# Attention scores as products with penalty and maximum rows, values in column groups, and the second expert product in plain fp32

## The chip, the core and the metric

The kernel runs on one core of one Trainium2 chip. The metric is device time in microseconds (us) for one launch. Five engines work side by side, each through its own list of instructions, and semaphores order them: TensorE (PE; its weight loads are shown as PEld), VectorE (DVE), ScalarE (ACT), GpSimd (POOL) and SyncE (SP), which here only issues transfers. TensorE writes to the eight banks of PSUM, from which DVE and ACT read; POOL reads and writes SBUF alone.

## The reference, cut to what matters

Tokens `x` are 2 rows of 2048 symbols out of 64. The first layer adds to each symbol's embedding 1.5 times the embedding of the nearest end symbol to its right (none, the first, or the second). So a position has one of 3 states and one of 64 symbols: 192 classes for each row of the batch, and all positions of a class have one and the same result. Both kernels compute 2 x 192 = 384 class rows, in three tiles of 128, and only at the end spread them over the 4096 positions.

```python
# attention, 8 heads of width 16; Q and K are one number per head and position
A = -(Q[:, :, :, None] - K[:, :, None, :]) ** 2
P = jax.nn.softmax(A / d ** 0.5, axis=-1)
O = jnp.einsum('bhts,bhse->bhte', P, V)          # then head_result @ Wm + input1
# 8 experts of 128 -> 512 -> 128, top 2 by logits, gates a softmax over the two
hid = jax.nn.gelu(jnp.einsum('nd,edf->nef', hf, W1) + b1, approximate=False)
expert_stack = jnp.einsum('nef,efd->ned', hid, W2) + b2
mixed = jnp.sum(gathered * gates_flat[:, :, None], axis=1)
return x + mixed
```

Over classes the softmax needs each class's number of positions as a weight, and classes that do not occur have to be left out. Before each block a layer norm stands inside another one, so that two roots are taken of one variance.

## The kernel before, in words

The order of the work is written out by hand: each engine has a block with its own list, in which loops and `wait_ge` on semaphores say what follows what. Nothing is reordered by a scheduler.

**Front (to L1087).** DVE finds the states and codes (L635 to L706), TensorE gathers the embeddings (L1035), counts the classes with 32 small bf16 products (L1041), turns the normed rows (L1046) and makes key and query numbers (L1052, L1059). POOL makes constants first and then the root of the variance (L447).

**Attention (L1087 to L1141).** A unit is one pair of heads of one tile, 12 in all. For a unit TensorE spreads the keys over the partitions (`keys`, L1087), ACT squares the difference to the query twice, once for each head (`squares`, L533), DVE finds the smallest (`nearest`, L812), ACT takes two exponentials (`exps`, L541), TensorE turns the result (`turn_probs`, L1100), ACT or DVE copies it to SBUF (`take`, L549, L821), and TensorE multiplies it with the counted values (`weighted`, L1120, L1123). DVE divides (`normalise_heads`, L829, L832), TensorE turns the heads back (L1134) and multiplies by `Wm` (L1141); the residual, two roots, a norm, a turn and the router follow (L842 to L867, L1147, L1151).

**Experts (L1194 to L1208).** fp32 numbers are split in two fp32r halves, high and low. Each of the 12 x 8 first products and 12 x 8 second products has 384 moving columns: high x high, high x low and low x high for each of the four quarters of 512 (`up`, L1194 to L1196; `down`, L1206 to L1208). ACT takes the gelu (L598), POOL makes the high half of it (L495), DVE the low half (`low_half`, L960), and only then may `down` begin on that quarter. The second product comes out with its 128 outputs on partitions, so gates have to be spread over partitions (L1218, L588); DVE weighs (L970), POOL adds up (L486).

**End.** TensorE turns and adds the last sums (L1268 to L1274), DVE splits the table in two halves (L1009, L1011), and 64 products with one-hot matrices (L1291) spread the class rows over all positions; ACT and DVE add the halves (L612, L1015) and SP stores.

Of the kernel before, what the change touches and what calls it, by code (L numbers as in the profile page):

```python
# [7 lines left out]
F32 = mybir.dt.float32  # L27
# [15 lines left out]
HA = HD + 1  # L43
LOW = 32
KR = LOW + B * H
# [5 lines left out]
PAIRS = H // 2  # L51
ABSENT = 1e18
BANK = 512
UNITS = NT * PAIRS
GR = LOW + E
# [3 lines left out]
def build(nc, x, weight, end_ids, columns, wv, wm, b_r, w1, ffn_columns, w2, out):  # L59
    ctx = ExitStack()  # L60
    with ctx:
# [3 lines left out]
        def sem(name):  # L65
# [8 lines left out]

# [3 lines left out]
        wv_diag = sb("wv_diag", [P, D])  # L78
        wm_sb = sb("wm_sb", [P, D])
        br_row = sb("br_row", [P, E])  # L80

        ffn_cols = sb("ffn_cols", [P, 2 * E + E * FT])
        wr_t, b2_col = ffn_cols[:, 0:E], ffn_cols[:, E:2 * E]
        b1_col = ffn_cols[:, 2 * E:].rearrange("p (e t) -> p e t", e=E)
# [4 lines left out]
        w2_hi = sb("w2_hi", [P, E, FT, D], F32R)  # L89
        w2_lo = sb("w2_lo", [P, E, FT, D], F32R)  # L90
# [3 lines left out]

        pick = sb("pick", [P, B * H], F32R)
        mixed_pick = sb("mixed_pick", [P, H, P], F32R)
        iota_part = sb("iota_part", [P, 1])
        iota_row = sb("iota_row", [P, SYM], BF16)
        iota_code = sb("iota_code", [P, B * STATES])
        hot_id = sb("hot_id", [P, HT])  # L100
        head_mask = sb("head_mask", [P, H])
        batch_sel = sb("batch_sel", [B * STATES, 3, B, H], BF16)
        state_absent = sb("state_absent", [B * STATES, STATES])
        before = sb("before", [P, E, E])
        neg_half = sb("neg_half", [P, NT])
        warm = sb("warm", [P, 1])
# [11 lines left out]
        state = sb("state", [P, B, J])  # L118
        cls = sb("cls", [P, B, J])
        hot_code = sb("hot_code", [P, B * J, B * STATES], BF16)  # L120
# [4 lines left out]
        count_row = sb("count_row", [B * STATES, 2, SYM])  # L125
        is_absent = sb("is_absent", [B * STATES, SYM])
        penalty = sb("penalty", [B * STATES, STATES, SYM], BF16)
        count = sb("count", [P, B * STATES])
        cls_row = sb("cls_row", [B * J, P], BF16)
        cls_dram = nc.dram_tensor("cls_dram", [1, B * J * P], BF16).ap()  # L130
        hot = sb("hot", [P, HT, J, P], F32R)


# [12 lines left out]
        q_cols = sb("q_cols", [P, H])  # L146
        k_cols = sb("k_cols", [P, 3, B, H])

        keys_hl = sb("keys_hl", [P, CLS], F32R)
        neg_q = sb("neg_q", [P, NT, H])  # L150

        v_aug = sb("v_aug", [P, STATES, PAIRS, 2, HA])

        v_cnt = sb("v_cnt", [P, B, STATES, PAIRS, 2 * HA])
        base_scale = sb("base_scale", [P, NT])
        base_shift = sb("base_shift", [P, NT])
        RING = 4
        ring = sb("ring", [P, 2, RING * STATES * P])
        dist = ring[:, 0].rearrange("p (r s m c) -> p r s m c", r=RING, s=STATES, m=2)

        iota_sym = (dist.rearrange("p r s m c -> p (r s m c)")[:, 0:SYM * B * J // 2].bitcast(BF16)
                    .rearrange("p (c t) -> p c t", c=SYM))
        near = sb("near", [P, UNITS, 2])
        prob_t = ring[:, 1].rearrange("p (r s q) -> p r s q", r=RING, s=STATES)
        cls_all = (ring[:].rearrange("p k n -> p (k n)")[:, 0:B * J * P // 2].bitcast(BF16)
                   .rearrange("p (k t) -> p k t", k=B * J))

        hot_sym = (prob_t.rearrange("p r s q -> p (r s q)")[:, 0:SYM * B * J // 2].bitcast(BF16)
                   .rearrange("p (c t) -> p c t", c=SYM))
        rden = sb("rden", [P, NT, PAIRS, 2])  # L170
        heads = sb("heads", [P, NT, PAIRS, 2, HD])
        heads_t = sb("heads_t", [P, NT, P])
        h1 = sb("h1", [P, NT, D])
# [8 lines left out]


        logit = sb("logit", [P, NT, E])
        above = sb("above", [P, NT, E, E])
        tie = xn[:].rearrange("p k d -> p (k d)")[:, 0:NT * E * E].rearrange("p (t o e) -> p t o e", t=NT, o=E)
        rank = sb("rank", [P, NT, E])
        top = sb("top", [P, NT, 1])
        shifted = sb("shifted", [P, NT, E])
        e_exp = sb("e_exp", [P, NT, E])  # L190
        chosen = sb("chosen", [P, NT, E])
        gsum = sb("gsum", [P, NT, 1])
        grec = sb("grec", [P, NT, 1])

        gate = sb("gate", [P, NT, P])
        gates_hl = sb("gates_hl", [P, ROWS], F32R)


        hid_hi = sb("hid_hi", [P, 2, FT, ROWS], F32R)
        hid_lo = sb("hid_lo", [P, 2, FT, ROWS], F32R)  # L200

        w1_flat = w1_f[:].rearrange("p e f -> p (e f)")
        hid = w1_flat[:, 0:2 * FT * ROWS].rearrange("p (k t r) -> p k t r", k=2, t=FT)
        base = w1_flat[:, 2 * FT * ROWS:2 * FT * ROWS + ROWS].rearrange("p (t d) -> p t d", t=NT)
        w_ln = w1_flat[:, 2 * FT * ROWS + ROWS:2 * FT * ROWS + 2 * ROWS].rearrange("p (t d) -> p t d", t=NT)

        w2_flat = w2_f[:].rearrange("p e t d -> p (e t d)")
        term = w2_flat[:, 0:2 * ROWS].rearrange("p (k r) -> p k r", k=2)
        acc = w2_flat[:, 2 * ROWS:3 * ROWS]
        gate_bc = w2_flat[:, 4 * ROWS:6 * ROWS].rearrange("p (k r) -> p k r", k=2)  # L210
        tab = hid_lo[:, 0].rearrange("p t r -> p (t r)")[:, 0:NT * 2 * D].rearrange("p (t k d) -> p t k d", t=NT, k=2)

# [10 lines left out]
        w2_in = [sem(f"w2_in{i}") for i in range(4)]  # L223
        y_out = sem("y_out")
        pool_step = sem("pool_step")
        ident_ready = sem("ident_ready")
        mask_ready = sem("mask_ready")
        iota_ready = sem("iota_ready")
        select_ready = sem("select_ready")
        diag_ready = sem("diag_ready")  # L230
        aug_zero = sem("aug_zero")
        key_zero = sem("key_zero")
        small_ident = sem("small_ident")
        mixed_ready = sem("mixed_ready")
        gather_ready = sem("gather_ready")
        h0_done = sem("h0_done")
        h0_ready = sem("h0_ready")
        var_ready = sem("var_ready")
        rstd_ready = sem("rstd_ready")
        var3_ready = sem("var3_ready")  # L240
        rstd3_ready = sem("rstd3_ready")
# [4 lines left out]
        qk_cols = sem("qk_cols")  # L246
        q_done = sem("q_done")
        v_done = sem("v_done")
        negq_ready = sem("negq_ready")
        total_ready = sem("total_ready")  # L250
        total_done = sem("total_done")
        carry_ready = sem("carry_ready")
        carry_done = sem("carry_done")
        hot_ready = sem("hot_ready")
        countrow_done = sem("countrow_done")
        countrow_ready = sem("countrow_ready")
        penalty_ready = sem("penalty_ready")
        keyrow_done = sem("keyrow_done")
        key_split = sem("key_split")
        count_done = sem("count_done")  # L260
        count_ready = sem("count_ready")
        cls_ready = sem("cls_ready")
        clsrow_done = sem("clsrow_done")
        clsrow_ready = sem("clsrow_ready")
        v_ready = sem("v_ready")
        kb_done = sem("kb_done")
        dist_ready = sem("dist_ready")
        near_ready = sem("near_ready")
        prob_ready = sem("prob_ready")
        pt_done = sem("pt_done")  # L270
        pt_act = sem("pt_act")
        pt_dve = sem("pt_dve")
# [42 lines left out]
        y_done = sem("y_done")  # L315
        y_hi = sem("y_hi")
        y_ready = sem("y_ready")
        dve_step = sem("dve_step")

# [1002 lines left out]
```

## Time and profile before

| what | us |
|---|---|
| median of 3 runs (121.88 to 122.96) | 122.94 |
| span of the profiled execution | 122.0 |
| busy: PE, DVE, POOL, ACT | 95.4, 89.6, 61.1, 60.8 |
| front, to the first key product of attention | 18.84 |
| attention and router, to the first low half of expert 0 | 18.84 to 63.16 |
| experts, to the last second product | 63.16 to 107.06 |
| sums and table, to the first one-hot product | 107.06 to 109.51 |
| one-hot products and stores | 109.51 to 122.0 |

For the profiled execution the page gives its span, 122.0 us from the first to the last instruction, and no time of its own; the median of the runs is 0.9 us longer. A stretch's row gives each engine's busy time in it, the number of instructions, and TensorE's granted clock as a share of 2.4 GHz. A row of a line gives what was busy there, the mean of one instruction in ns, and the idle time of its engine just before, with what ended it.

### The profile page before, as it was taken

To read this page: it belongs to the slowest core of one execution; us is meant where nothing else is said; L and a number is where in the kernel's file an instruction comes from. 1 tells how busy PE (TensorE), PEld (TensorE's weight loads), DVE (VectorE), ACT (ScalarE), POOL (GpSimd) and SP (SyncE) were. 2 spreads that over 40 slices of the span, in tenths; PEclk is the share of its full clock that TensorE was granted. 3 is DMA by queue.
4 is the path that set the end of the run, shared out by engine and by line. 5 is a ranking of instruction groups with operands and counts; after the bars stand their busy time and mean duration, and the time that the engine had idled before them with its cause. 6 is when DMAs were issued, how large, how long until landed. Compare 5 with 4: busy or idle time off the path is not lost.

```text
span 122.0 us, 1732 instructions
## 1 busy us (share of the span) xinstructions
PE 95.4 (78%) x507; PEld 87.2 (71%) x507; DVE 89.6 (73%) x222; ACT 60.8 (50%) x138; POOL 61.1 (50%) x90
## 2 busy tenths in 40 slices
PE   0083999697899668989799949995979799789940
PEld 0052759596899557978689849994968799779930
DVE  3769848869043797538799993598999987966860
ACT  0419304764999875200294523661636356307850
POOL 7926000009991740472449681599798679500000
PEclk9999999999999995555556995999999999999998
DMA  1599990000000000008000000000000000002772
GB/s 11 109 370 366 290 271 9 3 3 5 0 3 0 3 0 0 0 0 349 0 0 0 0 0 0 3 0 0 5 0 0 0 0 0 0 0 70 272 278 77
DMA packets 8169, 7.61 MB, mean 62 GB/s; under 512 B 1440, under 2 KB 6240, under 8 KB 8032
## 3 DMA queue, kind: packets, MB, share of 16 engines
q1 hardware_dynamic: 7440, 7.41, 19.1%
q10 hardware_dynamic: 720, 0.10, 0.5%
q8 instruction: 4, 0.07, 0.2%
q14 instruction: 5, 0.04, 0.1%
HBM read 5.40 MB, written 2.11 MB: 62 GB/s over the span
## 4 chain that ended last, share of the span: by engine, by line
PE 49%; DVE 33%; issue 7%; ACT 3%; DMA 2%; POOL 2%; DVEq 0%; POOLq 0%
DVE hid_lo L960 10%; PE ps L1291 6%; PE ps L1100 5%; PE ps L1123 5%; PE ps L1041 3%; PE ps L1206 3%; PE ps L1087 3%; PE ps L1207 3%; PE ps L1208 3%; DMA ends_i<-in_end_ids 2%; DVE hot L979 2%; PE ps L1120 2%; PE ps L1196 2%; PE ps L1195 2%; PE ps L1194 2%
## 5 line engine op out<-in xcount | busy, mean ns | idle before, releaser
L960 DVE TENSOR_TENSOR hid_lo<-w_f,hid_hi 128x384 fp32r<-128x384 f32 x32 | 27.4, 884 | 3.5 <-POOL hid_hi L495 3.5
L495 POOL TENSOR_SCALAR hid_hi<-w_f 128x384 fp32r<-128x384 f32 x32 | 22.5, 713 | 11.8 <-ACT w_f L598 11.5
L598 ACT ACTIVATE w_f<-ps,ffn_cols 128x384 f32<-128x384 f32 x32 | 18.3, 583 | 17.4 <-PE ps L1196 17.0
L1206 PE MATMUL ps<-hid_hi,w_hi 128*128 128x384 f32 x32 | 12.0, 375 | 4.0 <-issue 2.8
L1194 PE MATMUL ps<-hn_hi,w_hi 128*128 128x384 f32 (+2 forms) x35 | 13.3, 381 | 0.2 <-DVE hn_lo L863 0.2
L1196 PE MATMUL ps<-hn_hi,w_lo 128*128 128x384 f32 (+2 forms) x35 | 13.2, 377 | 0.0
L1195 PE MATMUL ps<-hn_lo,w_hi 128*128 128x384 f32 (+2 forms) x35 | 13.0, 373 | 0.0
L1100 PE MATMUL ps<-ident,ring 128*128 128x128 f32 x36 | 9.7, 400 | 4.3 <-ACT ring L541 4.1
L533 ACT ACTIVATE ring<-ps,neg_q 128x192 f32<-128x192 f32 x24 | 8.6, 418 | 8.2 <-PE ps L1087 8.2
L1207 PE MATMUL ps<-hid_lo,w_hi 128*128 128x384 f32 x32 | 11.4, 355 | 0.0
L1208 PE MATMUL ps<-hid_hi,w_lo 128*128 128x384 f32 x32 | 11.3, 352 | 0.0
L1123 PEld LDWEIGHTS ps<-v_cnt,ring 128*128 128x128 f32 x48 | 11.0, 332 | 0.1
L541 ACT ACTIVATE ring<-ring,near 128x192 f32<-128x192 f32 x24 | 9.6, 453 | 2.9 <-DVE near L812 2.9
L455 POOL TENSOR_TENSOR w_lo<-w_f,w_hi 128x512 fp32r<-128x512 f32 x8 | 10.7, 1346 | 0.0
L1123 PE MATMUL ps<-v_cnt,ring 128*128 128x34 f32 x48 | 10.7, 387 | 0.0
L1206 PEld LDWEIGHTS ps<-hid_hi,w_hi 128*128 128x128 f32 x32 | 6.4, 200 | 5.7 <-issue 5.6
L451 POOL TENSOR_TENSOR w_lo<-w_f,w_hi 128x512 fp32r<-128x512 f32 x8 | 10.1, 1288 | 0.0
L1100 PEld LDWEIGHTS ps<-ident,ring 128*128 128x128 f32 x36 | 5.8, 200 | 5.6 <-ACT ring L541 5.6
L460 POOL TENSOR_TENSOR rstd<-var,neg_half 128x1 f32<-128x1 f32 x6 | 3.2, 544 | 13.0 <-DVE var L846 13.0
L612 ACT ACTIVATE w_f<-ps 128x256 f32<-128x256 f32 x16 | 6.2, 385 | 5.0 <-PE ps L1291 3.7
L465 POOL TENSOR_TENSOR rstd<-var,neg_half 128x3 f32<-128x3 f32 x1 | 0.9, 864 | 15.2 <-DVE var L796 15.2
L1194 PEld LDWEIGHTS ps<-hn_hi,w_hi 128*128 128x128 f32 x35 | 8.0, 229 | 0.4 <-DVE hn_lo L863 0.3
(182 smaller groups left out, 215.2 us busy)
## 6 DMA issues: line engine op xcount, KB each, us to landing
w_f<-in_w SPq DMA_DIRECT2D x4, 512.0 KB, 6.9
w_f<-in_w SPq DMA_DIRECT2D x8, 256.0 KB, 6.9
out_y<-w_f SPq DMA_DIRECT2D x6, 256.0 KB, 2.5
ring<-cls_dram SPq DMA_DIRECT2D x1, 1024.0 KB, 4.6
out_y<-w_f SPq DMA_DIRECT2D x4, 128.0 KB, 2.4
wm_sb<-in_wm ACTq DMA_DIRECT2D x1, 64.0 KB, 2.5
emb<-in_weight SPq DMA_DIRECT2D x1, 32.0 KB, 2.8
ffn_cols<-in_ffn_columns ACTq DMA_DIRECT2D x1, 24.0 KB, 5.3
```

The costliest lines, as they stand in the source:

```text
L455: G.tensor_tensor(w2_lo[:, e], w2_f[:, e], w2_hi[:, e].bitcast(F32), ALU.subtract).then_inc(w2_lo_ready, 1)
L495: G.tensor_scalar(hid_hi[:, e % 2, f], hid[:, e % 2, f], 1.0, 0.0, ALU.mult, ALU.add).then_inc(hi_ready, 1)
L598: nc.scalar.activation(hid[:, e % 2, f], ps[:, n % 4, 0:ROWS], ACT.Gelu, bias=b1_col[:, e, f:f + 1]).then_inc(gelu_ready, 1)
L960: V.tensor_tensor(hid_lo[:, e % 2, f], hid[:, e % 2, f], hid_hi[:, e % 2, f].bitcast(F32), ALU.subtract).then_inc(lo_ready, 1)
L1100: mm = nc.tensor.transpose(ps[:, BK_PT + unit % 3, st * P:(st + 1) * P], dist[:, unit % RING, st].rearrange("p m c -> p (m c)"), ident[:])
L1123: mm = M(o[:, 0, n], prob_t[:, unit % RING, st], v_cnt[:, i // 2, st, k], start=(st == 0), stop=(st == STATES - 1))
L1194: M(dst, w1_hi[:, e, c], hn_hi[:, rows], start=True, stop=False)
L1195: M(dst, w1_hi[:, e, c], hn_lo[:, rows], start=False, stop=False)
L1196: return M(dst, w1_lo[:, e, c], hn_hi[:, rows], start=False, stop=True)
L1206: M(dst, w2_hi[:, e, f], hid_hi[:, e % 2, f], start=(f == 0), stop=False)
L1207: M(dst, w2_hi[:, e, f], hid_lo[:, e % 2, f], start=False, stop=False)
L1208: M(dst, w2_lo[:, e, f], hid_hi[:, e % 2, f], start=False, stop=(f == FT - 1)).then_inc(down_done, 1)
```

## The change

Nearly every stage is written anew; what is computed stays.

- **Scores.** Four groups of 32 rows, one for each pair of heads, hold rows that multiply to the score: the query times the key, the key's square, rows that put -1e18 on classes that don't occur, and rows for the maximum. `scores` makes a tile's scores with four products of 384 columns; DVE finds the maxima straight from PSUM, two banks at once (`maxima`); `turn_maxima` turns them with an identity product into rows of the query side, and ACT copies (`take_maxima`). `arguments` multiplies once more, now with the classes of the key on partitions, and ACT takes one exponential for a pair of heads (12 of 128x384 in place of 24 squares and 24 exponentials of 128x192 and 12 copies).
- **Values.** `values` has the counted values (32 columns of a pair of heads) as weights and the exponentials as moving operand: 96 plain fp32 products. Each writes the 32 partitions of its group, and the four groups follow one another in the innermost loop. Numerators and denominators come out already turned; DVE divides 128x128 by 128x128 (`normalise`).
- **Front.** More constants on POOL; the counts have 128 weight columns in place of 6; key and query rows have 384 columns.
- **Experts.** Expert 0's first product is plain fp32, tile by tile (`first_up`), as each tile of rows is ready. The second product is plain fp32 for all experts: the gelu's output is the weight operand and W2 moves, so rows come out on partitions, and DVE adds them with the gate as a scalar (`add_expert`). The halves of the gelu, those of W2, the spread gates and POOL's sums are gone. b2 comes in by one product with the gates.
- **Router and end.** The gate is half a tanh plus a half of the distance to the pair's mean; ACT makes the table's high half.

TensorE's work in attention, before: one unit of the first tile and the next one (`ring` holds the exponentials, `keys_hl` the keys).

```order
L1087 MATMUL ps<-keys_hl,mixed_pick 128x192
L1100 MATMUL ps<-ident,ring 128x128 [waits prob_ready]
L1100 MATMUL ps<-ident,ring 128x128 x2
L1123 MATMUL ps<-v_cnt,ring 128x34 [waits v_ready,clsrow_ready,pt_act]
```

After, the end of the second tile's arguments and the first tile's values (`prob` holds the exponentials, `max_pad` the maxima):

```order
L967 MATMUL ps<-quer_m,keys 128x128 [waits prob_ready]
L967 MATMUL ps<-quer_m,keys 128x128 x2
L949 MATMUL ps<-quer,ident_r 128x128 [waits querm_ready]
L951 MATMUL ps<-ident_r,max_pad 128x128 [waits pad_ready]
L987 MATMUL ps<-prob,v_num 32x128 [waits vnum_ready,prob_ready,negmax_ready,vden_ready]
L987 MATMUL ps<-prob,v_num 32x128 x11
L987 MATMUL ps<-prob,v_den 32x128 x12
L967 MATMUL ps<-quer_m,keys 128x128 [waits prob_ready,querm_ready]
```

Three products of values for each unit, spread among the other work, have become 24 in a row (48 for the middle tile, which has rows of both batches), and the next tile's arguments stand behind them.

POOL before, from its last constants to the first root of the variance (`rstd`):

```order
L441 MEMSET keys_hl 128x192
L442 MEMSET v_aug 128x408
L443 MEMSET mixed_pick 128x1024
L444 MEMSET gate 128x384
L447 TENSOR_TENSOR rstd<-var,neg_half 128x2
```

After, the part of its list that stands ahead of that root:

```order
L386 MEMSET prob 128x2048
L388 IOTA mark_m 5x384
L389 IOTA mark_s 5x384
...
L398 TENSOR_SCALAR basis_s<-mark_s 5x384
L399 TENSOR_SCALAR basis_m<-mark_m 5x384
L400 TENSOR_SCALAR sel_k<-place_k 5x128
L402 TENSOR_SCALAR sel_q<-place_q 5x128
L405 TENSOR_TENSOR basis<-basis_s,basis_m 5x384
...
L413 TENSOR_SCALAR wk_rows<-head_mask,cols 128x4x5 x2
L416 TENSOR_SCALAR wq_rows<-head_mask,cols 128x4x3 x2
L421 TENSOR_TENSOR rstd<-var,neg_half 128x2
```

The root, for which DVE and then TensorE wait, now comes behind the patterns (`basis`, `sel_k`, `sel_q`) and the weight rows.

The diff, cut to its core:

```diff
-            def squares(unit):
...
-            def nearest(unit):
-                dve.wait_ge(dist_ready, 2 * (unit + 1))
-                V.tensor_reduce(near[:, unit], dist[:, unit % RING].rearrange("p s m c -> p m s c"), AX.XY,
-                                ALU.min).then_inc(near_ready, 1)
...
+            def maxima(i):
...
+                for k in (0, 1):
+                    dve.wait_ge(score_done, 2 * i + k + 1)
+                    V.tensor_reduce(neg_max[:, i, 2 * k:2 * k + 2],
+                                    ps[:, BK_SCORE + 2 * k:BK_SCORE + 2 * k + 2, 0:ROWS].rearrange("p g (m n) -> p g m n", m=2),
+                                    AX.X, ALU.max, negate=True).then_inc(negmax_ready, 1)
...
+            def normalise(i):
+                dve.wait_ge(o_done, i + 1)
+                num, den = (ps[:, BK_O[i % 2], a:a + P] for a in (0, P))
...
+                V.reciprocal(rden[:, i % 2], den).then_inc(rden_ready, 1)
+                dve.wait_ge(rden_ready, i + 1)
+                V.tensor_tensor(heads_t[:, i], num, rden[:, i % 2], ALU.mult).then_inc(headst_ready, 1)
...
+            def scores(i, k):
...
+                for g in (2 * k, 2 * k + 1):
+                    mm = M(ps[:, BK_SCORE + g, 0:ROWS], quer[group(g), tile_cols(i)],
+                           keys[group(g)].rearrange("p s m c -> p m s c"), start=True, stop=True)
+                mm.then_inc(score_done, 1)
...
+            def values(i):
...
+                parts = ((0, 0, P),) if i == 0 else ((1, 0, P),) if i == 2 else ((0, 0, HALF), (1, HALF, P))
+                o = ps[:, BK_O[i % 2], 0:2 * P].rearrange("p (k q) -> p k q", k=2)
+                for b, a, z in parts:
+                    for k in range(2):
+                        for s in range(STATES):
+                            shared = v_den[:, b * STATES + s].rearrange("p m e -> p (m e)")
+                            for g in range(PAIRS):
+                                mm = M(o[group(g), k, a:z], shared if k else v_num[:, b, s, g], prob[:, i, g, s, a:z],
+                                       start=(s == 0), stop=(s == STATES - 1))
...
+            values(0)
+            arguments(2, every)
+            output(0)
+            values(1)
+            output(1)
+            turn_rows(0)
+            values(2)
+            route(0)
+            first_up(0)
...
-            def down(e, f):
...
-                M(dst, w2_hi[:, e, f], hid_hi[:, e % 2, f], start=(f == 0), stop=False)
-                M(dst, w2_hi[:, e, f], hid_lo[:, e % 2, f], start=False, stop=False)
-                M(dst, w2_lo[:, e, f], hid_hi[:, e % 2, f], start=False, stop=(f == FT - 1)).then_inc(down_done, 1)
...
+            def up(e):
+                pe.wait_ge(w1lo_ready, e)
...
+                for f in range(FT):
...
+                    pe.wait_ge(gelu_ready, gelus(e - 1, f))
...
+            def down(e):
...
+                pe.wait_ge(gelu_ready, gelus(e, FT - 1))
+                if e >= 2:
+                    pe.wait_ge(acc_ready, NT * (e - 1))
                 for i in range(NT):
...
+                    for f in range(FT):
+                        mm = M(ps[:, BK_DOWN[e % 2], tile_cols(i)], hid[:, e % 2, f, tile_cols(i)], w2_f[:, e, f],
+                               start=(f == 0), stop=(f == FT - 1))
+                mm.then_inc(down_done, 1)
...
+            for e in range(3, E):
+                up(e)
+                down(e - 1)
+            down(E - 1)
```

## Rows read from the trace of the kernel before

**Rows 1.** The page: the span, and TensorE's granted clock in 40 slices

```profile
span 122.0 us, 1732 instructions
PEclk9999999999999995555556995999999999999998
```

**Rows 2.** Stretches: length, busy us (instructions) by engine, granted clock, DMA share, GB/s

```profile
0.00:18.84 18.84, 9.83 (x53) 7.22 (x53) 12.84 (x48) 6.22 (x11) 7.96 (x30) 1.00 0.82 231
45.80:63.16 17.36, 15.70 (x67) 14.13 (x66) 11.51 (x44) 5.25 (x13) 6.33 (x9) 0.50 0.15 61
76.60:107.06 30.46, 26.58 (x148) 25.21 (x148) 27.62 (x35) 15.49 (x29) 24.30 (x29) 1.00 0.00 1
107.06:109.51 2.45, 2.06 (x19) 1.89 (x18) 1.74 (x5) 0.00 (x0) 0.00 (x0) 1.00 0.00 0
109.51:122.00 12.49, 7.78 (x64) 7.57 (x64) 7.14 (x18) 6.16 (x16) 0.00 (x0) 0.96 0.47 170
```

**Rows 3.** Groups by line and shape: busy us, mean ns, idle before

```profile
L960 DVE TENSOR_TENSOR hid_lo<-w_f,hid_hi 128x384 fp32r<-128x384 f32 x32 | 27.4, 884 | 3.5 <-POOL hid_hi L495 3.5
L495 POOL TENSOR_SCALAR hid_hi<-w_f 128x384 fp32r<-128x384 f32 x32 | 22.5, 713 | 11.8 <-ACT w_f L598 11.5
L598 ACT ACTIVATE w_f<-ps,ffn_cols 128x384 f32<-128x384 f32 x32 | 18.3, 583 | 17.4 <-PE ps L1196 17.0
L486 POOL TENSOR_TENSOR w_f<-w_f 128x384 f32<-128x384 f32 x6 | 7.7, 1288 | 0.2 <-DVE w_f L970 0.2
L812 DVE TENSOR_REDUCE near<-ring 128x2 f32<-128x384 f32 x12 | 6.4, 543 | 0.0
L612 ACT ACTIVATE w_f<-ps 128x256 f32<-128x256 f32 x16 | 6.2, 385 | 5.0 <-PE ps L1291 3.7
L829 DVE RECIPROCAL rden<-ps 128x8 f32<-128x8 f32 x2 | 0.4, 208 | 2.3 <-PE ps L1123 2.3
L970 DVE SCALAR_TENSOR_TENSOR w_f<-ps,ffn_cols,w_f 128x128 f32<-128x128 f32 x1 | 0.3, 341 | 0.0
L946 DVE RECIPROCAL grec<-gsum 128x3 f32<-128x3 f32 x1 | 0.2, 175 | 0.0
```

**Rows 4.** TensorE in order of time: start us, us, merged instructions

```profile
11.24 1.92 PE L1041 MATMUL ps<-ring,hot_code 128*6 128x64 bf16 x16 [2.68 <-DVE ring L706]
...
19.81 1.53 PE L1071 MATMUL ps<-wv_diag,xn_twice 128*128 128x128 f32 x6
...
31.00 0.90 PE L1100 MATMUL ps<-ident,ring 128*128 128x128 f32 x3 [1.41 <-ACT ring L541]
...
40.09 0.55 PE L1100 MATMUL ps<-ident,ring 128*128 128x128 f32 x3
...
55.15 0.80 PE L1141 MATMUL ps<-wm_sb,heads_t 128*128 128x128 f32 x2
...
59.04 0.59 PE L1151 MATMUL ps<-ffn_cols,hn_t 128*128 128x8 f32 x2 [0.51 <-DVE hn_t L855]
...
77.15 0.34 PE L1206 MATMUL ps<-hid_hi,w_hi 128*128 128x384 f32 x1
77.32 0.34 PE L1207 MATMUL ps<-hid_lo,w_hi 128*128 128x384 f32 x1
...
107.39 0.61 PE L1271 MATMUL ps<-ident,w_f 128*128 128x128 f32 x4
107.83 0.61 PE L1274 MATMUL ps<-ident,w_f 128*128 128x128 f32 x4
```

**Rows 5.** POOL in order of time: start us, us

```profile
1.68 0.20 POOL L410 IOTA iota_row<- 128x64 bf16 x1
...
2.09 1.10 POOL L416 TENSOR_SCALAR_AFFINE_SELECT head_mask<-head_mask 128x8 f32<-128x8 f32 x1
...
5.64 0.98 POOL L443 MEMSET mixed_pick<- 128x1024 f32 x1
...
10.19 0.72 POOL L447 TENSOR_TENSOR rstd<-var,neg_half 128x2 f32<-128x2 f32 x1 [3.18 <-DVE var L694]
```

More of the change, by code:

```diff
@@ L50, with build @@
 HALF = 64
[L51 to L52 removed]
+GRP = 32
+BIG = 1e18
 BANK = 512
[L54 to L55 removed]
 HT = 2 * B
[L59 removed]
+R_SQ, R_M1, R_MAX, R_PEN = 3, 5, 8, 16
+def build(nc, x, weight, end_ids, columns, wv, wm, b_r, w1, ffn_columns, b2, w2, out):
     ctx = ExitStack()
@@ L161, in build @@
[L161 to L169, printed above, removed]
@@ new lines, in _ @@
+            weigh_values(0)
+            take_maxima(0)
+            weigh_values(1)
+            exps(0)
+            take_maxima(1)
+            for i in range(NT):
+                residual_base(i)
+            exps(1)
+            take_maxima(2)
+            high_w1(4)
+            high_w1(5)
+            exps(2)
+            A(warm2[:], iota_part[:], ACT.Gelu)
+            act.wait_ge(small_in, 16 * SMALL)
+            take_rows(0)
+            high_w1(6)
+            take_rows(1)
+            high_w1(7)
@@ new lines, in arguments @@
+            def arguments(i, pairs):
+                pe.wait_ge(querm_ready, i + 1)
+                for g in pairs:
+                    n = i * PAIRS + g
+                    if n == 0:
+                        pe.wait_ge(vown_ready, 1)
+                    if n == 1:
+                        pe.wait_ge(h0_ready, 2)
+                    if n == 2:
+                        pe.wait_ge(clsrow_ready, 1)
+                    if n >= ARGS:
+                        pe.wait_ge(prob_ready, n - ARGS + 1)
+                    for s in range(STATES):
+                        mm = M(ps[:, BK_ARG + n % ARGS, s * P:(s + 1) * P], keys[group(g), s].rearrange("p m c -> p (m c)"),
+                               quer_m[group(g), tile_cols(i)], start=True, stop=True)
+                    mm.then_inc(arg_done, 1)
@@ L1162, in _ @@
-            keys(2)
-            for unit in range(UNITS):
-                i, k = unit // PAIRS - 1, unit % PAIRS
-                if i >= 0 and k == 3:
-                    output(i)
-                if unit >= 2:
-                    weighted(unit - 2)
-                if unit + 3 < UNITS:
-                    keys(unit + 3)
-                if i >= 0 and k == 2:
-                    turn_back(i)
-                if unit == 9:
-                    route(0)
-                turn_probs(unit)
-                if unit == 8:
-                    turn_rows(0)
@@ new lines, in _ @@
+            every = range(PAIRS)
+            for k in range(2):
+                scores(0, k)
+            turn_maxima(0)
+            for k in range(2):
+                scores(1, k)
+            arguments(0, every)
+            turn_maxima(1)
+            for k in range(2):
+                scores(2, k)
+            arguments(1, every)
+            turn_maxima(2)
+            values(0)
[4 more added lines that the diff above has]
+            turn_rows(0)
@@ new lines, in gelus @@
+            def gelus(e, f):
+                return NT * FT + (e - 1) * FT + f + 1 if e else NT * FT
+            def up(e):
+                pe.wait_ge(w1lo_ready, e)
+                if e == 1:
+                    pe.wait_ge(hnlo_ready, NT)
+                for f in range(FT):
+                    c = slice(f * P, (f + 1) * P)
+                    dst = ps[:, f, 0:ROWS]
+                    pe.wait_ge(gelu_ready, gelus(e - 1, f))
+                    M(dst, w1_hi[:, e, c], hn_hi[:], start=True, stop=False)
+                    M(dst, w1_hi[:, e, c], hn_lo[:], start=False, stop=False)
+                    M(dst, w1_lo[:, e, c], hn_hi[:], start=False, stop=True).then_inc(up_done, 1)
@@ new lines, in _ @@
+            up(1)
+            down(0)
+            up(2)
+            pe.wait_ge(gate_ready, 1)
+            for i in range(NT):
+                mm = nc.tensor.transpose(ps[0:E, BK_GATE, tile_cols(i)], gate[:, i], ident[:])
+            mm.then_inc(gatet_done, 1)
+            down(1)
+            pe.wait_ge(gatet_ready, 1)
+            for i in range(NT):
+                mm = M(ps[:, BK_B2, tile_cols(i)], gate_t[:, tile_cols(i)], b2_rows[:], start=True, stop=True)
+            mm.then_inc(b2_done, 1)
```

1218 lines of the change are left out of this document (531 added, 687 removed).

## The prediction

> **What bounds it now.** I read the page first (span and clock slices), then a table of stretches, then the lines of the longest stretch, then TensorE and POOL in order of time. The profiled span is 122.0 us [rows 1], 0.94 below the median; whatever lies around the span I carry over unchanged.
>
> The reader should see four parts. The front ends at 18.84, and no engine is busy for most of it: semaphores pass work from one to the next [rows 2]. Attention follows, to 63.16; in its second part TensorE is busy 15.70 of 17.36 us at a granted clock of 0.50, half of 2.4 GHz [rows 2]. The slices show full speed at the start [rows 1], but that is where no clock was recorded: three turning products take 0.90 us at 31.00 and 0.55 at 40.09 [rows 4], so until about 39 TensorE ran at 1.2 GHz too. The experts are bound by DVE, 27.62 of 30.46 us [rows 2], nearly all of it the 32 low halves at 884 ns [rows 3]; TensorE, 26.58, stands right behind. The tail is 2.45 + 12.49 [rows 2].
>
> For prices I need a plain fp32 product of 128 moving columns. It is issued as two pieces; four pieces take 0.61 with the next group 0.44 behind [rows 4], so a piece costs 0.111 at full speed and by the same count 0.213 at half (six pieces in 1.53 with the last one's length in it, [rows 4]). A 384-column fp32r product follows its neighbour after 0.174 [rows 4], 0.35 at half speed.
>
> **Front: first score product at 25.0 instead of 18.84.** POOL waits, as before, until about 3.2 for DVE's copy (1.10 us for eight columns, [rows 5]) and does small operations to 5.1. New are 2048 columns of zeros, twice the 0.98 of 1024 [rows 5], to 7.05; two patterns of 384 and small ones, about 1.6 (0.20 for 64 and 0.98 for 1024 bound the 384 ones, [rows 5]), to 8.65; scalings of 384 at most 0.71 [rows 3] and of 128, to 10.1; a sum of 384, at most 1.29 [rows 3], to 11.2; weight rows to 12.4; and only then the root, 0.72, to 13.1, where it was done at 10.91 [rows 5]. Those 2.2 us are on the path, since DVE's norm and TensorE's turns wait for that root. Norm, turns and copy: 15.1. Key and query rows are 12 times 128 fp32 columns in pieces, 12 x 0.213 = 2.6, to 17.7. The 32 counts stand next in TensorE's list: 16 took 1.92 with six weight columns [rows 4], so 0.11 each, 3.5, to 21.2. With 128 weight columns they may cost more; up to 0.213 is +3.3. The value product is 6 x 0.22 = 1.3. DVE then makes keys and own values, 1.5, and the count row with copy and product 0.9: 24.9, say 25.0. Bounds: 22.8 if the patterns go by unnoticed, 28.3 with the dearest counts.
>
> **To the first product of values: 12.1, at 37.1.** First maximum 4.2: two score products (0.95 with the last one's length), two reductions over 768 columns from PSUM at twice less a little of 543 ns [rows 3], 0.95 each, then parts 0.45, turn 0.5, copy 0.35. Remaining scores 0.65. Arguments: 12 products of 128 columns at 0.213, 2.55; turn 0.45; second tile's scores 1.3, arguments 2.55, turn 0.45. Four exponentials a tile at most 583 ns [rows 3], 2.3, are covered by the 2.55 of arguments; were those at full speed, ACT would be late by 1.0 a tile.
>
> **Values to the second first-product: 26.6, at 63.7.** The 96 products are 192 pieces: 48, 96 and 48 for the tiles, the middle ones of 64 columns. No row shows products of different column groups side by side. Bounds for a 128-column piece: 0.111 one after another [rows 4], 0.028 if four run together. I take 0.055, pairs, since the two neighbouring ends differ fourfold and an issue every 0.055 to 0.06 is the closest that TensorE shows for 64 columns at full speed (half of 0.11, [rows 4]). First tile: 30 pieces at half speed (0.107), 18 at full, 4.3. Normalise 1.45: hop 0.25, reciprocal 0.9, product 0.3. That reciprocal is read from 175 ns for 3 columns and 208 for 8 [rows 3], 6.6 ns a column; its low end is 341 ns as for another 128x128 operation from PSUM [rows 3]. Output 0.5. Middle tile 96 x 0.055 = 5.3, which with a 64-column floor I do not lower by overlap; then normalise, double norm and output 2.4. Third tile 2.7, then route, norm and normalise 2.2. Output to route takes 3.9 in before (55.15 to 59.04, [rows 4]); plus 0.5, as ACT's copy stands behind gelus of expert 0: 4.4. Then the last tile of `first_up`, 8 x 0.213 = 1.7, and its four gelus 1.6.
>
> **Experts 36.9 + 2.5.** Seven first products of 12 x 0.174 = 2.09: 14.6. Eight second products of 24 pieces at 0.111 = 2.66: 21.3. Gate turns and b2, nine pieces, 1.0. TensorE was sparse just before, and after such a time it showed half speed for long (45.80 to 63.16, [rows 2]); 5 us of it cost 2.5. In return DVE's 27.4 and POOL's 22.5 and 7.7 [rows 3] go. They give only 4.5 of time, since TensorE is late next. ACT's gelus, 4 x 583 = 2.33 [rows 3] of every 4.75, lie beside `down` of the expert before; were that cover gone, 2.33 an expert would show. DVE's three weighted sums, about 1.0 an expert, leave it room for the one-hot matrices.
>
> **Tail 14.3.** Three sums at 341 ns [rows 3], copy 0.35, difference 0.29 and hops, 1.85 instead of 2.45; the 64 products and stores keep 12.49 [rows 2]. ACT's copies there, 385 ns [rows 3], are unchanged. The class rows on SP's queue now return long before the first use and cost nothing, covered by attention.
>
> **Sum.** 25.0 + 12.1 + 26.6 + 39.4 + 14.3 = 117.4; with 0.94, **118.3**. Against before: front +6.2, attention -5.6, experts -4.5, tail -0.6.
>
> **Rivals.**
> - *Serial values.* Different column groups do not overlap at all. The 128-column pieces cost 0.111 instead of 0.055, 96 of them: +5.4, **123.7**. For it: no product of before overlaps its neighbour beyond its fill (0.111 to 0.174 spacing, [rows 4]). Against it: there every product uses the whole array.
> - *Half speed through values* (the slower side). The place is `values`, first to last. The clock was 0.50 in a stretch with TensorE busy for nine tenths of it [rows 2], so a full engine alone does not bring the clock up; and a chain from DVE to TensorE interrupts each tile here. 12.3 becomes 20.5 (192 x 0.107): +8.2, **126.5**; and serial too, near 137. It decides once values cost over 18.2 us, as 118.3 + 5.9 passes 124.2. Against it: in the same kernel the speed did rise near 39, in the midst of denser turning and weighting [rows 4].
> - *Drain on a change of shape.* A product of 32 columns next to one of 128 waits until the array is empty. A product by itself lasts 0.34 where its neighbour follows after 0.174 [rows 4], so a change costs about 0.2, and some 20 changes +4: **122.3**. The Trainium skill, "TensorEngine Tiling (Array Packing)", section "Key Properties", says that changing the tiling mode drains TensorE; no row here shows it.
> - *Better than forecast.* Reciprocal at its low end (-1.7 over three tiles) and four groups together (-2.7): **113.9**. For it: nothing in the rows but the lower bounds.
>
> By the Trainium skill, "TensorE: Matmul & The Clock Gate", Part 3 on packing, three products in different column groups were measured 2.38 times as fast as one by one; no row of before shows it, and with it the time would be about 113 as an estimate.
>
> **Chances.** Forecast 0.38 (its own range 115 to 122, from the bounds of front and reciprocal), serial 0.25, half speed 0.20, drain 0.09, better 0.08. One per cent, about what a measurement of this kernel can tell, puts the lines at 121.7 and 124.2. Faster: nearly all of the forecast, the better case, and a third of the drain, with a little of serial, 0.50. Slower: half speed and half of serial, 0.33. Within: 0.17. The range runs from 113.5 to 129.0, which takes in all but half speed with serial values, and the outer ends of the front.
>
> **What would show it.** The first score product near 25, and POOL's root ending near 13. The spacing of the 48 pieces of the first tile's values: 0.055 confirms pairs, 0.11 at full clock is serial, 0.21 half speed and serial. The 128x128 reciprocal near 0.9. Full clock from about 40. In the experts, TensorE busy for nearly all the time, ACT's gelus inside `down`, 4.75 us an expert. The prediction is wrong if TensorE waits there for gelus or for DVE's sums, if the front passes 28, or if values take over 18 us.

## The result and the profile after

The changed kernel takes 113.62 us (median of 4 runs, 112.7 to 114.99) against 122.41 for the kernel before on the same chip: a ratio of 0.922, 95% interval 0.913 to 0.931. The ratio goes by the fast runs alone (112.70 and 112.75 after); 114.49 and 114.99 are slower executions of the same program. A later repeat gave 114.65 and a ratio of 0.938 (0.931 to 0.945); one execution of each is compared below. The forecast was 118.3. The side was right, the size was not: 8.8 us were gained where the forecast had 4.6. That 113.62 still lies in the stated range, which begins at 113.5, is luck: two of the four runs lie below it.

The page of the changed kernel answers to [rows 1]:

```profile
span 110.9 us, 1919 instructions
PEclk9999999985555559966995899999999999999997
```

The stretches answer to [rows 2], with the same columns. They end at the first score product, the first product of `values`, the first product of expert 1, the end of the last second product, the first one-hot product, and the end:

```profile
0.00:26.77 26.77, 13.46 (x66) 10.56 (x67) 13.26 (x38) 7.05 (x19) 15.87 (x50) 0.95 0.59 163
26.77:39.05 12.28, 7.50 (x45) 5.73 (x45) 9.64 (x23) 7.10 (x20) 4.53 (x4) 0.50 0.24 88
39.05:58.61 19.56, 14.40 (x245) 11.90 (x244) 10.72 (x35) 10.99 (x29) 10.66 (x14) 0.85 0.01 2
58.61:97.82 39.21, 39.20 (x285) 38.64 (x285) 13.75 (x38) 15.40 (x29) 1.46 (x3) 0.96 0.00 1
97.82:99.34 1.52, 0.00 (x0) 0.03 (x1) 1.42 (x6) 0.83 (x3) 0.00 (x0) 1.00 0.00 0
99.34:110.90 11.56, 7.71 (x64) 7.51 (x64) 6.90 (x17) 6.18 (x16) 0.00 (x0) 0.94 0.50 182
```

The first numbers of these rows are the terms of the sum, in the forecast's order:

| step | forecast | measured | off by |
|---|---|---|---|
| front, to the first score product | 25.0 | 26.77 | +1.8 |
| to the first product of values | 12.1 | 12.28 | +0.2 |
| values to expert 1 | 26.6 | 19.56 | -7.0 |
| experts | 39.4 | 39.21 | -0.2 |
| sums, one-hot products, stores | 14.3 | 13.08 | -1.2 |
| sum | 117.4 | 110.9 | -6.5 |

In the expert row TensorE is busy for 39.20 of 39.21 us and DVE for 13.75: the bound moved where the forecast put it. The third step is the one that failed. TensorE in order of time shows its inside (start, duration with the last one's length in it, engine, line, what, count):

```profile
35.22 0.47 PE L951 MATMUL ps<-ident_r,max_pad 128*128 128x128 f32 x1
35.63 0.69 PE L938 MATMUL ps<-keys,quer 32*128 32x384 f32 x4
...
38.68 0.43 PE L951 MATMUL ps<-ident_r,max_pad 128*128 128x128 f32 x1
39.05 1.51 PE L987 MATMUL ps<-prob,v_num 128*32 128x128 f32 x24
40.33 1.33 PE L987 MATMUL ps<-prob,v_den 128*32 128x128 f32 x24
41.59 0.57 PE L967 MATMUL ps<-quer_m,keys 32*128 32x128 f32 x9
...
43.61 0.54 PE L987 MATMUL ps<-prob,v_num 128*32 128x64 f32 x24
...
44.64 0.52 PE L987 MATMUL ps<-prob,v_den 128*32 128x64 f32 x24
46.56 0.49 PE L997 MATMUL ps<-wm_sb,heads_t 128*128 128x128 f32 x2 [1.40 <-DVE heads_t L750]
...
47.52 0.94 PE L987 MATMUL ps<-prob,v_num 128*32 128x128 f32 x24
48.22 1.53 PE L987 MATMUL ps<-prob,v_den 128*32 128x128 f32 x24
49.67 0.60 PE L1009 MATMUL ps<-ffn_cols,hn_t 128*128 128x8 f32 x2
...
77.97 2.84 PE L1074 MATMUL ps<-w_f,hid 128*128 128x128 f32 x24
...
82.74 2.84 PE L1074 MATMUL ps<-w_f,hid 128*128 128x128 f32 x24
```

The first tile's 48 pieces run from 39.05 to 41.59, 2.54 us or 0.053 a piece, at half speed until 41.35. One such piece alone takes 0.213 there (a row of such pieces stands under the third order of loops below): four run at once. The middle tile's 96 pieces need 1.55 at full speed. The last tile's 48 need 2.15, because the granted clock is half once more, 0.50 from 48.22 on. Together 6.2, where the forecast had 12.3.

### The profile page after: what moved, and what is told of

It is laid out like the page before. It is cut to its first block, busy times and chain, and to the rows that moved or that the text cites. A ratio compares the mean times of both kernels' runs of the same rounds, so it can differ in the third digit from the quotient of the medians.

```text
span 110.9 us, 1919 instructions
## 1 busy us (share of the span) xinstructions
PE 82.3 (74%) x701; PEld 74.4 (67%) x701; DVE 55.7 (50%) x154; ACT 47.6 (43%) x116; POOL 32.5 (29%) x70
## 4 chain that ended last, share of the span: by engine, by line
PE 66%; POOL 13%; ACT 8%; DVE 7%; issue 3%; POOLq 0%; DVEq 0%
PE ps L1074 19%; PE ps L1105 7%; PE ps L987 6%; PE ps L1062 5%; PE ps L1064 5%; PE ps L1063 5%; PE ps L912 3%; PE ps L967 3%; ACT hid L563 3%; PE ps L1017 2%; DVE neg_max L733 2%; POOL prob L386 2%; PE ps L904 1%; POOL basis_m L399 1%; POOL basis_s L398 1%
## 5 line engine op out<-in xcount | busy, mean ns | idle before, releaser
L579 ACT ACTIVATE hid<-ps,ffn_cols 128x384 f32<-128x384 f32 x28 | 15.2, 582 | 17.9 <-PE ps L1064 17.9
L1074 PE MATMUL ps<-w_f,hid 128*128 128x128 f32 x192 | 22.6, 275 | 0.0
L1074 PEld LDWEIGHTS ps<-w_f,hid 128*128 128x128 f32 x192 | 22.4, 192 | 0.0
L844 DVE SCALAR_TENSOR_TENSOR acc<-ps,gate,acc 128x128 f32<-128x128 f32 x24 | 6.9, 345 | 15.0 <-PE ps L1074 15.0
L1062 PE MATMUL ps<-hn_hi,w_hi 128*128 128x384 f32 x28 | 10.8, 384 | 1.3 <-ACT hid L563 1.3
L437 POOL TENSOR_TENSOR w_lo<-w_f,w_hi 128x512 fp32r<-128x512 f32 x7 | 8.8, 1265 | 8.3 <-ACT w_hi L484 8.3
L1064 PE MATMUL ps<-hn_hi,w_lo 128*128 128x384 f32 x28 | 10.0, 357 | 0.0
L1063 PE MATMUL ps<-hn_lo,w_hi 128*128 128x384 f32 x28 | 10.0, 357 | 0.0
L1105 PE MATMUL ps<-tab,hot 128*128 128x256 f32 x64 | 7.7, 280 | 1.5 <-DVE tab L863 1.5
L1105 PEld LDWEIGHTS ps<-tab,hot 128*128 128x128 f32 x64 | 7.5, 188 | 1.7 <-issue 1.7
```

The lines of the kernel that those rows point to most:

```text
L437: G.tensor_tensor(w1_lo[:, e], w1_f[:, e], w1_hi[:, e].bitcast(F32), ALU.subtract).then_inc(w1lo_ready, 1)
L579: A(hid[:, e % 2, f], ps[:, f, 0:ROWS], ACT.Gelu, bias=b1_col[:, e, f:f + 1]).then_inc(gelu_ready, 1)
L844: V.scalar_tensor_tensor(out=acc[:, i], in0=ps[:, BK_DOWN[e % 2], tile_cols(i)], scalar=gate[:, i, e:e + 1], in1=acc[:, i], op0=ALU.mult, ...
L1062: M(dst, w1_hi[:, e, c], hn_hi[:], start=True, stop=False)
L1063: M(dst, w1_hi[:, e, c], hn_lo[:], start=False, stop=False)
L1064: M(dst, w1_lo[:, e, c], hn_hi[:], start=False, stop=True).then_inc(up_done, 1)
```

## The experiments

**Is it the neighbours in the list?** The loops of `values` are turned round, so that one group's three states follow one another:

```diff
-                        for s in range(STATES):
-                            for g in range(PAIRS):
+                        for g in range(PAIRS):
+                            for s in range(STATES):
                                 mm = M(o[group(g), k, a:z], ...)
```

> The changed kernel with the loops of `values` turned round: the three states of one group of 32 columns follow one another before the next group begins, so most neighbours write the same group. Theory (products of different column groups run side by side only when they are neighbours in TensorE's list): the first tile's values grow from 2.54 us to about 8.7 (41 steps of 0.213 at half speed), the middle ones from 1.55 to about 4.6, the last from 2.15 to 4.6 or more; together +9 to +13, near 124 us against 112.7. Rival (a product with 32 weight columns is cheap by itself, whatever stands beside it): unchanged within 1 us.

It took 115.6 us (ratio 0.944, 0.939 to 0.950): neither. Its stretches of `values`, one row for each tile:

```profile
38.62:42.90 4.28, 4.28 (x49) 3.50 (x48) 0.00 (x0) 1.31 (x3) 1.28 (x1) 0.53 0.00 0
44.92:47.60 2.68, 2.65 (x97) 2.48 (x96) 0.98 (x5) 1.69 (x3) 1.47 (x3) 1.00 0.03 6
49.47:51.98 2.51, 2.51 (x49) 2.31 (x48) 1.27 (x6) 1.33 (x3) 1.41 (x3) 1.00 0.01 3
```

The first tile took 4.28 instead of 2.54, not 8.7. So either a piece with 32 weight columns is partly cheap by itself, or the overlap reaches past the next neighbour.

**Two groups at a time.** Groups 0 and 1 alternate through all states, then 2 and 3 (`for h in (0, 2)`, with `for g in (h, h + 1)` innermost).

> The changed kernel with groups 0 and 1 alternating through all three states, then groups 2 and 3. Theory (side by side among neighbours): steps of two products instead of four, 24 x 0.213 = 5.1 for the first tile instead of 2.54, and double for the others; together +5 to +6, near 118 us. This is what the prediction took for the kernel itself. Rival (each group has a queue of its own that looks far ahead): unchanged.

The profiled execution took 114.37 us (median of the runs 116.14) with a span of 112.6. The first tile took 3.15 to the next product (39.33 to 42.48, at half speed), against 5.1 for pairs. The theory of neighbours falls.

```profile
39.33 1.51 PE L988 MATMUL ps<-prob,v_num 128*32 128x128 f32 x20
...
41.04 1.51 PE L988 MATMUL ps<-prob,v_den 128*32 128x128 f32 x20
42.48 0.74 PE L967 MATMUL ps<-quer_m,keys 32*128 32x128 f32 x9
```

**One group for as long as can be.** Now `for g in range(PAIRS)` is the outermost loop, around the batch rows, the numerators and denominators and the states.

> The changed kernel with the group of 32 columns as the outermost loop of `values`: 12 products in a row (12 pieces; 24 for the middle tile) write one group before the next begins. Theory (each column group works through its own list, and TensorE hands products out in order until the list of that group is full; from the earlier order by states, where 48 pieces took about 20 steps of 0.213 instead of 12, each list holds about four): three times eight steps more, 12 + 24 = 36 steps, so 7.7 us for the first tile at half speed against 2.54, about 3.8 against 1.55 and 4 against 2.15: +8 to +10, near 121 us. Rival 1 (a product with 32 weight columns is cheap by itself): like the order by states, 4.1 us for the first tile and near 115.6. Rival 2 (the lists are long): near 112.7.

It took 122.36 us, a ratio of 1.005 (1.001 to 1.009) to the kernel before: with this order the whole change is worth nothing. The rows are the first and the middle tile, then TensorE at the start of the first tile and at the end of the middle tile's first group:

```profile
38.60:44.50 5.90, 5.90 (x49) 5.12 (x48) 0.00 (x0) 1.31 (x3) 1.27 (x1) 0.68 0.00 0
46.52:51.49 4.97, 4.97 (x97) 4.81 (x96) 0.98 (x5) 1.69 (x3) 2.31 (x3) 1.00 0.01 3
...
38.60 1.49 PE L987 MATMUL ps<-prob,v_num 128*32 128x128 f32 x6
...
47.55 0.33 PE L987 MATMUL ps<-prob,v_den 128*32 128x64 f32 x3
47.67 0.24 PE L987 MATMUL ps<-prob,v_num 128*32 128x64 f32 x1
47.72 0.22 PE L987 MATMUL ps<-prob,v_den 128*32 128x64 f32 x1
47.75 0.22 PE L987 MATMUL ps<-prob,v_num 128*32 128x64 f32 x1
```

The middle tile took 4.97 at full speed, 96 pieces at 0.052: nearly what one after another costs (64 columns, 0.056 each), against 0.016 in the changed kernel. The first took 5.90 and not 7.7, since the clock rose to full at 42.36 inside it. Cheap pieces are excluded, and so are long lists: six pieces of one group take 1.49 at half speed, 0.213 each and 0.42 for the last. What fits all four orders is that each column group works off its own short list. With four pieces to a list, steps of 0.213 at half speed give 12 for the changed kernel's first tile (2.56 us; 2.54 measured), 12 + 2 = 14 for two groups (2.98; 3.15 to the next product) and 6 + 7 x (6 - 4) = 20 for one group (4.26; 4.28). Here the middle tile gets 24 + 3 x (24 - 4) = 84 steps of 0.056, 4.7 us; 4.97 to the next product. These are estimates from the runs' own steps. The last rows show such a list directly: all pieces of the first group, its last denominators (`v_den`) included, stand ahead of the second group's numerators (`v_num`) in the program, yet the last ones of the first alternate with the first ones of the second. Only at such a handover do two groups run side by side in this order.

**The second product alone.** The kernel before, with W2 as plain fp32 weights and the gelu's 384 columns moving, and no halves of either (in the change itself the gelu's output is the weights and W2 moves):

```diff
-                M(dst, w2_hi[:, e, f], hid_hi[:, e % 2, f], start=(f == 0), stop=False)
-                M(dst, w2_hi[:, e, f], hid_lo[:, e % 2, f], start=False, stop=False)
-                M(dst, w2_lo[:, e, f], hid_hi[:, e % 2, f], start=False, stop=(f == FT - 1)).then_inc(down_done, 1)
+                M(dst, w2_f[:, e, f], hid[:, e % 2, f], start=(f == 0), stop=(f == FT - 1)).then_inc(down_done, 1)
```

> The kernel before with one part of the change alone: the second expert product in plain fp32 (W2 as weights, the gelu's 384 columns moving, two pieces each), without the halves of the gelu and of W2 on POOL, DVE and ACT. Theory (the experts are bound by the halves, TensorE is next): 16 x 0.333 = 2.7 us of second product and 2.1 of first one for each expert, 4.9 with the spread gates, so the stretch of 43.9 us falls to about 40 and the time from 122.4 to about 118.5. Rival (TensorE is already as long as DVE there): within 1 us of 122.4.

116.02 us, ratio 0.950 (0.941 to 0.959): more than expected, and alone most of what the whole change gains. From its first to its last second product, and for one expert:

```profile
62.51:99.46 36.95, 36.95 (x161) 28.35 (x160) 12.02 (x17) 19.96 (x38) 7.77 (x6) 1.00 0.00 1
...
75.29:80.14 4.85, 4.85 (x22) 3.78 (x22) 2.70 (x3) 2.70 (x5) 1.45 (x1) 1.00 0.00 0
```

TensorE is busy throughout, 4.85 us an expert as reckoned (4.9). The expectation counted eight first products into the stretch, which holds seven: 8 x 4.85 - 2.1 = 36.7, not 40, and there lies the surplus. The rest of the change then brings the span from 114.0 to 110.9.

**POOL's list in the front.** The root moves ahead of `sel_k`, the zeros behind the weight rows, and TensorE turns the normed rows before the pattern products:

```diff
-            G.memset(hot_code.bitcast(F32), 0.0).then_inc(hot_zero, 1)
...
+            root(1, 1)
             G.tensor_scalar(sel_k[:], place_k[:]...
...
-            root(1, 1)
+            G.memset(hot_code.bitcast(F32), 0.0).then_inc(hot_zero, 1)
```

> The changed kernel with POOL's first root moved ahead of the patterns' last five instructions, the 2048 columns of zeros moved behind the weight rows, and TensorE's turn of the normed rows moved ahead of the pattern products. Theory (POOL's list stands on the path of the front): root ends near 10.7 instead of 15.97, key products begin near 14.0 instead of 17.74, first score product near 23 instead of 26.77, about 109 us against 112.7. Rival (with the zeros late, DVE's one-hot codes and so the counts become the bound): counts wait until 17.5 or later, a gain under 3 us.

The first score product came at 24.75, 2.0 earlier, but the time was 112.33 us (110.92 to 114.56; ratio 0.913, 0.903 to 0.924), 0.4 below the 112.7 of the changed kernel's profiled run (its own profiled run took 112.18). Key products began at 14.68 and the counts, as the rival said, waited for DVE (the last two rows are stretches):

```profile
14.68 1.62 PE L903 MATMUL ps<-xn_t,wk_rows 128*128 128x192 f32 x4 [0.83 <-POOL wq_rows L420]
...
18.16 3.69 PE L911 MATMUL ps<-prob 128*128 128x64 bf16 x32 [0.58 <-DVE prob L631]
...
42.81 0.87 PE L986 MATMUL ps<-prob,v_num 128*32 128x64 f32 x24
...
37.06:57.58 20.52, 14.96 (x244) 12.51 (x244) 10.76 (x36) 11.24 (x29) 10.85 (x14) 0.75 0.01 2
57.58:97.35 39.77, 39.76 (x285) 39.20 (x285) 13.66 (x37) 15.46 (x29) 1.37 (x3) 0.94 0.00 1
```

The last three rows tell where the gain went between these two executions. The 24 pieces took 0.54 in the changed kernel's and 0.87 here: TensorE was still at half speed. From the first values to expert 1 it is 20.52 instead of 19.56, in the experts 39.77 instead of 39.21. In its page the clock is half for eight slices, from 22 to 44 us; in the changed kernel for six, from 25 to 42.

**The changed kernel once more,** unaltered.

> The changed kernel itself, unaltered, beside the others of this call: 112.7 us, or up to 2 us more where TensorE's clock rises at other moments.

114.65 us (113.97 to 116.72). Its stretches, cut at the same events as above:

```profile
0.00:26.93 26.93, 13.64 (x67) 10.74 (x67) 13.27 (x38) 7.04 (x19) 15.84 (x50) 0.95 0.58 162
26.93:39.21 12.28, 7.48 (x45) 5.71 (x45) 9.65 (x23) 7.10 (x20) 4.52 (x4) 0.50 0.22 88
39.21:59.52 20.31, 14.76 (x244) 12.33 (x244) 10.36 (x35) 11.23 (x29) 10.49 (x13) 0.75 0.01 2
59.52:99.80 40.28, 40.27 (x285) 39.70 (x285) 14.06 (x38) 15.36 (x29) 1.72 (x4) 0.93 0.00 1
```

Up to the first values the two executions agree within 0.2 us. Behind that, the granted clock is 0.75 instead of 0.85 and 0.93 instead of 0.96, and the stretches are 0.75 and 1.07 longer: the same program is 2 us slower at a lower granted clock. It rises to full at 47.95 instead of 41.35, and in the experts at 65.0 instead of 61.8.

This bears on the earlier root as well. Beside this execution, whose clock was as low (0.75 and 0.93), the kernel with the root moved has a span of 110.4 against 112.9: the front's 2 us arrive in full. They seem lost only beside the faster execution of the changed kernel. That an earlier front delays the clock's rise is not shown.

**Fillers.** Products of the identity with itself, whose result nobody reads, stand in eight gaps of TensorE's list, 43 of them (the expectation miscounts both); nothing else is changed:

```diff
+            def fill(bank, n):
+                for _ in range(n):
+                    M(ps[:, bank, 0:P], ident[:], ident[:], start=True, stop=True)
```

> The changed kernel with products of the identity with itself, whose result nobody reads, in six gaps of TensorE's list (45 products, 90 pieces; ahead of the pattern products, the normed rows, the count row, the first maxima, the second tile's output, the third tile's turn and router, and expert 1). Theory (TensorE runs at half speed because it is idle in between, and the path of attention hangs on its speed): the granted clock is 1.00 from about 30 us on instead of half until 41.35, first arguments and values of tile 0 take half, expert 1 begins at full speed (-1.6); together -3 to -5, near 109 us. Rival (ACT's exponentials and DVE's maxima are as long as TensorE's half-speed work, and the fillers delay what comes behind): within 1.5 us of 112.7.

111.8 us (ratio 0.915, 0.904 to 0.926).

```profile
PEclk9999995555558755589999999999999999999997
```

Full clock from 30 did not come: the page shows it near full for two slices only, 33 to 39, and then half until about 47. What came is the end: expert 1 began at full speed.

**Root first and fillers.** Both edits together, with 37 filler products:

> The kernel with POOL's root ahead of the patterns, with the same kind of fillers in TensorE's gaps. The earlier front alone brought the first score product 2.0 us forward, but the time only 0.5, and its trace shows TensorE at half speed until 44.98 instead of 41.35. Theory (the clock took it back): with the fillers both gains stay, the time is 2 us below that of the fillers alone, near 107 us. Rival (something else than the clock took it back, such as DVE's own list): same as the fillers alone.

**109.91 us** (109.55 to 110.85), ratio 0.904 (0.895 to 0.913), the fastest version tried, and below both kernels: 1.9 less than the fillers alone, as the theory had it, though not 107. Its span is 107.8 us; its stretches:

```profile
0.00:24.80 24.80, 18.32 (x87) 15.30 (x88) 12.66 (x38) 7.16 (x19) 16.34 (x50) 0.93 0.63 176
24.80:36.71 11.91, 8.71 (x65) 7.03 (x65) 10.12 (x23) 6.99 (x20) 4.56 (x4) 0.77 0.25 91
36.71:56.91 20.20, 18.39 (x278) 16.16 (x278) 10.35 (x35) 11.24 (x29) 10.51 (x13) 0.80 0.01 2
56.91:94.66 37.75, 37.73 (x285) 37.17 (x285) 14.09 (x38) 15.04 (x29) 1.75 (x4) 1.00 0.00 1
```

The front's 2 us are kept here, and the experts take 37.75 at a clock of 1.00 instead of 39.21 at 0.96. The second row shows the limit: at 0.77 instead of 0.50 the way to the first values is only 0.4 shorter. TensorE waits 1.85 there for the first maxima on DVE (to 29.86), and 0.68 and 0.60 for exponentials on ACT.

**Denser fillers.** Last, 17 instead of 10 fillers ahead of the first maxima, and two ahead of each tile's fourth pair of arguments.

> The kernel with POOL's root ahead of the patterns and fillers, with 17 instead of 10 filler products ahead of the first maxima and two more ahead of each tile's fourth pair of arguments, where TensorE waits 0.56 us for an exponential. Theory (the clock fell back at 31.21 because TensorE was idle around the first maxima and between the arguments): full speed from about 24 to the end, values and arguments of all tiles at full speed; ACT's exponentials, 4 x 0.49 for a tile, then set the pace, so -1.5 to -2.5 against the fillers as they were, near 107.5 us. Rival (ACT and DVE set that pace already, and fillers are in the way): 109 to 111.

110.58 us (ratio 0.907, 0.903 to 0.912): inside the rival's 109 to 111. The clock still fell back, to half from about 36 to 46, and the longer run of fillers, at half speed for most of its length, held up the turn of the first maxima (30.94 instead of 29.86). Steady full speed in attention was not reached in any version, and what it would give stays open.

## Why the prediction was right or wrong

- **The bound.** Right: with the halves gone, TensorE sets the experts' pace, 4.77 us for each in the changed kernel (77.97 to 82.74 above; 4.75 forecast), and no gelu or sum is waited for. That the whole step came out at 39.2 for 39.4 is partly luck: at full clock throughout it takes 37.75 (root first and fillers), 0.85 more than the forecast's 36.9, and the half speed at its start cost 1.5, not 2.5.
- **Values, the step that failed.** "I take 0.055, pairs" and, for the middle tile, "a 64-column floor I do not lower by overlap". That groups overlap was right; the term was mis-sized. The four groups run at once and the smaller pieces gain in nearly the same proportion (0.016 each instead of 0.055): 6.2 us instead of 12.3, which is 6.1 of the 7.0 that this step is off. The other 1.0 lies behind the last values, 8.94 us to expert 1 (49.67 to 58.61) where the sum has 9.9. I chose the middle of two far ends from rows that held no two products in different groups; no row could price it. The Trainium skill, "TensorE: Matmul & The Clock Gate", Part 3 on packing, has 2.38 for three groups, and the estimate of about 113 by it came nearer than mine; this case's trace shows about fourfold for four.
- **Better than forecast.** This rival, given 0.08, had the mechanism that came, four groups together, and its 113.9 is the nearest number. The nearness is luck: it priced the four groups at -2.7, which is 96 pieces at 0.028 less and leaves the middle tile's at 0.055, and they brought -6.1; the cheap reciprocal, its other -1.7, did not come.
- **Serial values.** Not what this kernel does, but a loop order away: with groups kept apart the values take 15.0 us (5.90, 4.97 and 4.14 for the tiles), where that rival has 17.7, and the time is 122.4, near its 123.7. The order of four nested loops costs about as much as the whole change gains.
- **Half speed through values.** Its premise held in part: in the profiled execution the clock was half until 41.35 and again from 48.2 on. With four groups at once that costs the values about 1.8 us, not 8 (an estimate: at full clock a tile of 48 pieces takes 1.45, 47.31 to 48.76 in the kernel with the root moved, against 2.54 and 2.15).
- **Drain.** It is there, at a smaller price. A piece of 0.42 at half speed is followed by one of its own shape after 0.213, so the next starts 0.21 before the first ends. Where the shape changes it starts only about 0.07 before: by the rows above the first and the last tile's values end at 41.66 and 49.75, and the next products start at 41.59 and 49.67; the turn of the maxima ends at 39.11, and the values start at 39.05. By starts alone, since ends are modelled: the last tile's last piece begins at 49.32 and the next product 0.35 later, not 0.213. So a change costs about 0.14 at half speed and 0.09 at full (0.27 long, 0.109 apart). Eleven such changes between 26.77 and 58.61, seven of them at half speed, make 1.3 us as an estimate, where the rival has +4 and the forecast nothing. The Trainium skill, "TensorEngine Tiling (Array Packing)", section "Key Properties", states a drain at such a change; this trace agrees, with these prices.
- **The 0.94.** In every listed run of both kernels the time is 1.7 to 1.8 longer than the span (112.7 against 110.9 in the profiled one). So the profiled execution of the kernel before, with its span of 122.0, took about 123.8 as an estimate, longer than any of its four timed runs (121.74 to 122.96), and the 0.94 mixes two executions. With 1.8 the forecast's sum would be 119.2; the slip hid some of the miss.
- **The front, +1.8.** POOL's list was on the path as said, but dearer. The two patterns on 5 partitions x 384 took 1.5 each, not at most 0.71, and the two of 128 columns, for which the sum leaves nothing, 0.63 each, so the root ended at 15.97 instead of 13.1. Some 1.1 of that came back, mostly behind the counts:

```profile
8.45 1.50 POOL L398 TENSOR_SCALAR basis_s<-mark_s 5x384 f32<-5x384 f32 x1
10.03 1.53 POOL L399 TENSOR_SCALAR basis_m<-mark_m 5x384 f32<-5x384 f32 x1
...
15.24 0.73 POOL L421 TENSOR_TENSOR rstd<-var,neg_half 128x2 f32<-128x2 f32 x1
```

- **Small prices that held:** the reciprocal of 128x128 at 0.95 (0.9 forecast, from 6.6 ns a column), the 32 counts with 128 weight columns at 3.7 us, no dearer than with six, and the exponentials.

```profile
L748 DVE RECIPROCAL rden<-ps 128x128 f32<-128x128 f32 x3 | 2.9, 953 | 3.6 <-PE ps L987 3.6
L912 PE MATMUL ps<-prob 128*128 128x64 bf16 x32 | 3.7, 288 | 0.0
L526 ACT ACTIVATE prob<-ps 128x384 f32<-128x384 f32 x12 | 5.1, 490 | 2.3 <-PE ps L967 2.2
```

- **The tail, -1.2.** The one-hot products start 0.33 earlier than reckoned, and 0.93 less passes from them to the end (11.56 against 12.49); the 64 products and copies take the same, and the difference lies behind the last store's issue (2.57 us to the end, at 108.33, against 3.44 before).

## What to carry to other kernels

Where an operation has no row in the trace, and its ends are a factor of four apart, the middle is no forecast: give both ends as cases. When small products go to different column groups, put the groups innermost in the loop, since a run of one group holds up all that stands behind it once that group's own short list is full. Before crediting or writing off a gain of one or two us, compare the granted clock of each stretch: here it moves one and the same program by 2 us.

## What the runs showed of the hardware that was not expected

- Plain fp32 products of 32 weight columns in four groups run four at a time: 0.053 us a piece at half speed against 0.213. Loops that stay on one group lose it once they stay for more than about four pieces (first tile 4.28 us for runs of 6 pieces; nearly serial for runs of 24).
- In such loops, where one group hands over to the next, pieces that stand later in the program start before earlier ones of the group before (47.67 to 47.75 above).
- A change of shape between neighbouring products costs TensorE about 0.09 us at full and 0.14 at half speed.
- The same program on the same inputs had its clock rise at 41.35 or at 47.95, and 2 us of time with it.
- On POOL a comparison and a multiplication on 5 partitions of 384 took 1.5 us, twice the 713 ns of a multiplication and an addition on 128 partitions of 384 [rows 3]; which of the differences makes it dearer is not shown.
